# Attention and expert choice on one core: the first rows' load and transposes moved ahead in the setup

## The diff under test

x's first block is loaded between Wk and Wq instead of after Wv. Its statistics on DVE come right after the gate weights are centred, its 1/std on POOL ahead of the clearing of `vxh`, its normalisation first on ACT. PE transposes it between Wq's transposes and the values; ACT splits off the high part between two copies of Wq's transpose, DVE the low part before it copies the values. The values now go to the PSUM banks 2 and 3 of the keys (before: 6 and 7) and so wait for the keys' eviction. The transposes of the gate weights come ahead of fold 0 instead of behind it, fold 2 waits for the values' eviction, fold 6 for Wo's transposes instead of for the rows, and DVE's eight low parts of the values are spread over folds 4 to 7 instead of 5 to 7.

```diff
 def sp_setup(sp):
             sp.dma_start(wk_sb, ...)
+            sp.dma_start(XB[:, 0], x_blk[0]).then_inc(d_x[0], 16)
             sp.dma_start(wq_sb, ...)
             sp.dma_start(wv_sb, ...)
-            sp.dma_start(XB[:, 0], x_blk[0]).then_inc(d_x[0], 16)
 def pool_setup(pool):
+            pool_rstd1(pool, 0, 0)
             pool.memset(vxh[:].bitcast(F32), 0.0).then_inc(c_vx, 1)
-            pool_rstd1(pool, 0, 0)
             pool.wait_ge(p_kv, 2)
             pool.memset(vxl[:].bitcast(F32), 0.0).then_inc(c_vx, 1)
 def pe_setup(pe):
-            keys_or_values(wk_sb, 2)
+            keys_or_values(wk_sb)
             pe.wait_ge(d_wq, 16)
             ...
+            pe.wait_ge(a_xn, 1)
+            pe_xT(0)
             pe.wait_ge(d_wv, 16)
-            keys_or_values(wv_sb, 6)
+            pe.wait_ge(e_kv, 1)
+            keys_or_values(wv_sb)
+            pe.wait_ge(e_gcen, 1)
+            pe.wait_ge(v_xTl, 1)
+            for c in range(KD):
+                last = nc.tensor.transpose(ps[:, 6, c * E:(c + 1) * E], gw_sb[:, c * P:(c + 1) * P],
+                                           ident[0:E, 0:E])
+            last.then_inc(p_gwT, 1)
             for t in range(KD):
                 pe.wait_ge(e_wqT[t % 2], t // 2 + 1)
             terms = pe_gate_terms()
-            pe.wait_ge(e_kv, 1)
             for n in range(NA):
+                if n == 2:
+                    pe.wait_ge(e_kv, 2)
                 if n == 6:
-                    pe.wait_ge(v_xTl, 1)
+                    pe.wait_ge(e_woT, KD)
                 pe_fold(pe, n, terms if n >= 6 else None)
-                if n == 0:
-                    pe.wait_ge(e_gcen, 1)
-                    pe.wait_ge(e_kv, 2)
-                    for c in range(KD): ...      # the four transposes of gw_sb
-                if n == 4:
-                    pe.wait_ge(a_xn, 1)
-                    pe.wait_ge(e_woT, KD)
-                    pe_xT(0)
 def act_setup(act):
+            act_normalise(act, XB[:, 0], rs1, nb1, XN, g_nb1, a_xn, 0)
             wqT_even(0)
+            act_xTh(act, 0)
             wqT_even(2)
             for n in range(NA):
                 act_fold(act, n)
                 ...
-                if n == 1:
-                    act_normalise(act, XB[:, 0], rs1, nb1, XN, g_nb1, a_xn, 0)
-                if n == 4:
-                    act_xTh(act, 0)
 def dve_setup(dve):
             nc.vector.tensor_scalar(gw_sb[:], gw_sb[:], gw_mean[:], ...)
+            dve.wait_ge(d_x[0], 16)
+            stats(XB[:, 0], st1, v_st1)
+            dve.wait_ge(v_st1, 1)
+            aggregate(st1, mv1, v_mv1)
             ...
             for t in range(1, KD, 2): ...        # odd copies of Wq's transpose
-            dve.wait_ge(d_x[0], 16)
-            stats(XB[:, 0], st1, v_st1)
-            dve.wait_ge(v_st1, 1)
-            aggregate(st1, mv1, v_mv1)
+            dve_xTl(dve, 0)
             dve.wait_ge(p_kv, 2)
             nc.vector.tensor_copy(vxc[:]...,
-                                  ps[:, 6:8, 0:2 * B * J]).then_inc(e_kv, 1)
+                                  ps[:, 2:4, 0:2 * B * J]).then_inc(e_kv, 1)
             ...
                 if n == 4:
-                    dve_xTl(dve, 0)
-                if n == 5:
                     dve.wait_ge(c_vx, 2)
-                if n >= 5:
-                    for m in range(2 * KD * (n - 5) // 3, 2 * KD * (n - 4) // 3):
+                if n >= 4:
+                    for m in (2 * n - 8, 2 * n - 7):
                         dve.wait_ge(e_vxh, m + 1)
                         ...
```

More of the change, by code:

```diff
@@ L302, in pe_setup, with keys_or_values @@
             pe_warm(WARM[1])
-            def keys_or_values(w, bank):
+            def keys_or_values(w):
                 for t in range(KD):
                     for c in range(KC):
-                        last = nc.tensor.matmul(ps[:, bank + t // 2, (t % 2) * B * J:(t % 2 + 1) * B * J],
+                        last = nc.tensor.matmul(ps[:, 2 + t // 2, (t % 2) * B * J:(t % 2 + 1) * B * J],
                                                 w[:, c, t * P:(t + 1) * P],
```

## What the kernel has to compute

```python
# x (2,2048,512), ctx (2,77,384)
n = layernorm(x)
q, k, v = n @ Wq, ctx @ Wk, ctx @ Wv            # 8 heads of 64
x = x + softmax(q k^T / 8) v @ Wo + bo
n = layernorm(x)
probs = softmax(n @ gate_w^T)                   # 8 experts
g, m = top_k(probs of one expert over the rows, k=512)
x[m] += g * (gelu(n[m] @ w1[e]) @ w2[e])        # for every expert
```

## The kernel as it stood

| what | us |
|---|---|
| time, median of 3 runs | 1690.21 |
| lowest and highest | 1687.84, 1694.06 |
| the profiled execution's own time | 1687.66 |
| its span in the profile | 1685.9 |
| PE busy | 1668.4 (99%) |
| DVE busy | 1090.4 (65%) |
| ACT busy | 828.3 (49%) |
| POOL busy | 347.3 (21%) |

### Its profile

How to read it: one execution, slowest core, us unless ns; L and a number is a source line. 1 busy time by engine, 2 the same in 40 slices (tenths; PEclk the granted TensorE clock), 3 DMA queues, 4 the chain that set the end, 5 groups by cost and what they waited for, 6 DMA issues and landing times.

```text
span 1685.9 us, 23463 instructions
## 1 busy us (share of the span) xinstructions
PE 1668.4 (99%) x8732; PEld 1427.3 (85%) x8732; DVE 1090.4 (65%) x2010; ACT 828.3 (49%) x1931; POOL 347.3 (21%) x412
## 2 busy tenths in 40 slices
PE   8999999999999999999999999999999999999997
PEld 8999999878888888888888888888888888888886
DVE  7555697877766657655755575557555755675663
ACT  4778777633333334444644454445444544464441
POOL 3233234111121023300240034003400430041002
PEclk9999999999999999999999999999999999999999
DMA  3243436334335253511341135113411441142003
GB/s 132 76 138 113 150 126 219 120 125 125 125 91 177 62 146 110 141 51 50 76 125 51 50 76 125 51 50 81 120 50 51 86 115 51 51 88 63 25 1 50
DMA packets 76678, 156.40 MB, mean 93 GB/s; under 512 B 4461, under 2 KB 5641, under 8 KB 76569
## 3 DMA queue, kind: packets, MB, share of 16 engines
q1 hardware_dynamic: 62201, 121.36, 21.3%
q0 software_dynamic: 14336, 33.56, 10.1%
q10 hardware_dynamic: 32, 0.03, 0.0%
HBM read 121.38 MB, written 33.55 MB: 92 GB/s over the span
## 4 chain that ended last, share of the span: by engine, by line
PE 96%; ACT 1%; DVE 1%; DMA 1%; POOL 0%; issue 0%; POOLq 0%; SPq 0%
PE ps L2093 10%; PE ps L2091 10%; PE ps L2092 10%; PE ps L2071 9%; PE ps L2070 9%; PE ps L2069 9%; PE ps L1232 4%; PE ps L1234 4%; PE ps L1233 4%; PE ps L1982 4%; PE ps L1969 3%; PE ps L1971 3%; PE ps L1983 3%; PE ps L1984 3%; PE ps L1970 3%; PE ps L2028 1%
## 5 line engine op out<-in xcount | busy, mean ns | idle before, releaser
L2091 PE MATMUL ps<-v2h,hhS 128*128 128x512 f32 x768 | 300.5, 391 | 0.0
L2093 PE MATMUL ps<-v2h,hlS 128*128 128x512 f32 x768 | 298.9, 389 | 0.0
L2092 PE MATMUL ps<-v2l,hhS 128*128 128x512 f32 x768 | 298.9, 389 | 0.0
L2069 PE MATMUL ps<-Th,Wh 128*128 128x512 f32 x672 | 261.4, 389 | 0.0
L2070 PE MATMUL ps<-Tl,Wh 128*128 128x512 f32 x672 | 261.4, 389 | 0.0
L2071 PE MATMUL ps<-Th,Wl 128*128 128x512 f32 x672 | 261.4, 389 | 0.0
L1527 POOL DMA_INDIRECT out_dram<-YS,tok_idx x48 | 83.0, 1729 | 804.9 <-DVE YS L1891 796.5
L1673 ACT ACTIVATE v2h<-w_raw 128x512 fp32r<-128x512 f32 x96 | 57.5, 622 | 308.7 <-PE ps L2093 308.7
L1891 DVE SCALAR_TENSOR_TENSOR YS<-ps,tok_gate,YS 128x512 f32<-128x512 f32 x144 | 106.6, 749 | 132.2 <-PE ps L2093 132.2
L2093 PEld LDWEIGHTS ps<-v2h,hlS 128*128 128x128 f32 x768 | 144.2, 188 | 29.8
L2092 PEld LDWEIGHTS ps<-v2l,hhS 128*128 128x128 f32 x768 | 144.3, 188 | 29.4
(11 more groups left out here) (281 smaller groups left out, 3592.0 us busy)
## 6 DMA issues: line engine op xcount, KB each, us to landing
w_raw<-in_L_ffn_w_dram SPq DMA_DIRECT2D x80, 1024.0 KB, 5.6
XB<-in_x_dram SPq DMA_DIRECT2D x16, 512.0 KB, 4.1
XR<-in_x_dram SPq DMA_DIRECT2D x16, 512.0 KB, 6.3
out_dram<-X SPq DMA_DIRECT2D x16, 512.0 KB, 5.0
xn_rows<-XN SPq DMA_DIRECT2D x16, 512.0 KB, 5.6
w_raw<-in_L_xattn_Wq_dram SPq DMA_DIRECT2D x1, 1024.0 KB, 8.8
wo_sb<-in_L_xattn_Wo_dram SPq DMA_DIRECT2D x2, 512.0 KB, 12.0
w_raw<-in_L_xattn_Wk_dram SPq DMA_DIRECT2D x1, 768.0 KB, 5.4
```

The costliest lines, as they stand in the source:

```text
L2069: nc.tensor.matmul(ps[:, bank, :], wh, th, start=(idx in OPENS and k == 0), stop=False, **go_on)
L2091: nc.tensor.matmul(ps[:, bank, :], th, wh, start=(t == 0), stop=False)
L2092: nc.tensor.matmul(ps[:, bank, :], th, wl, start=False, stop=False)
L2093: last = nc.tensor.matmul(ps[:, bank, :], tl, wh, start=False, stop=(t == GF - 1))
```

## Forecast, written ahead of the run

The prediction took TensorE, busy 99% of the span, as the bound: minus 2.6 us of waits, plus 1.3 to 1.9 us for x's load ahead of Wq, gives 0.7 to 1.3 us saved. It forecast 1689.3 us, range 1685.5 to 1693.0.

## Timing with the edit

The kernel needs nearly the same time, 0.23% less.

| what | before, us | after, us |
|---|---|---|
| time, median of 20 runs each | 1687.76 | 1684.74 |
| lowest and highest of the 20 | 1686.27, 1694.06 | 1683.58, 1686.51 |
| profiled execution, its own time | 1687.66 | 1684.68 |
| its span | 1685.9 | 1683.0 |

The ratio is 0.9977 (95% interval 0.9971 to 0.9984): the kernel became faster by 2.7 to 4.9 us, 0.16% to 0.29%. The medians differ by 3.0 us, the two profiled spans by 2.9.

What follows compares the result with a forecast made beforehand.

Steps and rivals of the forecast that it cites:

- Two waits of 1.3 us would go: Setup on TensorE: waits before the rows' transposes and score fold 6, both put down to ACT's and DVE's splits; up to 2.6 us.
- x's 512 KB ahead of Wq would cost TensorE 1.3 to 1.9 us: Setup loads: x travelling ahead of Wq delays TensorE by 1.3 to 1.9 us, at the rates Wq and Wv came.
- The values' wait for the keys' eviction would be hidden: Setup: keys' eviction on DVE about 1.5 us later; TensorE still has 3.1 us of transposes, so no wait expected.
- TensorE's own work decides, and the gain is simply carried on behind the setup: Whole span: TensorE busy 99%, its own work unchanged; full behind the setup, so the 0.7 to 1.3 us gain carries on.
- The sum: Setup on TensorE: minus 2.6, plus 1.3 to 1.9, gives 0.7 to 1.3 us saved, perhaps a little less.
- The time and its range: Whole kernel: 1689.3 us, range 1685.5 to 1693.0; chance 0.96 of within 0.5%.

## Looking back

### Why the prediction was wrong

The change saves about 3 us of 1688, and the main cause is the one that was predicted: two standstills of TensorE in the setup are gone. In both profiles of the kernel before TensorE waited 1.3 us for the last pieces of Wo's transpose and 1.3 us for the low part of the transposed first rows; in both profiles of the changed kernel neither wait is there. The first scores begin at 31.57 and 31.29 us, before at 33.94 and 33.51: 2.2 to 2.4 us earlier. Counted from the start of Wq's transposes, which takes the loads out, they begin after 20.46 and 20.55 us, before after 23.37 and 23.48: 2.9 us less. The predicted time was 1689.3 us with a gain of 0.7 to 1.3 us; measured were 1684.74 us and a gain of 3.0 (medians of 20 runs each).

- **Two waits of 1.3 us would go.** They did, but the cause was half right. The prediction put both down to the splits of the rows among the folds' evictions, and for the first that was wrong. With x loaded and normalised early and the rows' transposes and splits left among the folds, the first wait fell to 0.4 us and the second stayed at 1.3: the first came mainly from the 1.5 us normalisation on ScalarE ahead of the folds' evictions. The second went only in the kernels in which the splits had moved too.
- **x's 512 KB ahead of Wq would cost TensorE 1.3 to 1.9 us.** This is the step that failed first: a term mis-sized. Wq's transposes began at 11.11 us, before at 10.57, so 0.54 us; in the second pair of profiles 0.71 (10.74 and 10.03). The five profiles with the early load have 10.74 to 11.11 us, the three with the late one 9.89 to 10.57, so even the two farthest apart differ by less than 1.3. With the load moved alone they began at 10.82, and the time was that of before (1687.79 and 1687.77 us). The prediction took its rate from the gaps between landings, as if nothing else moved in such a gap. But loads overlap in flight. The DMA's rates in the first 12 us, before, are in the last column, GB/s (ahead of it the granted clock and the DMA share; the columns in front are the engines' busy times):

```profile
2.00:4.00 2.00, 2.00 (x11) 2.00 (x10) 0.22 (x1) 1.05 (x1) 1.87 (x19) 1.00 0.79 218
4.00:6.00 2.00, 1.68 (x14) 1.13 (x13) 0.94 (x2) 0.00 (x0) 2.00 (x1) 1.00 1.00 322
6.00:8.00 2.00, 1.13 (x9) 1.16 (x10) 1.93 (x3) 0.00 (x0) 2.00 (x1) 1.00 0.92 324
8.00:10.00 2.00, 2.00 (x18) 2.00 (x16) 1.93 (x3) 0.00 (x0) 0.31 (x1) 1.00 1.05 409
10.00:12.00 2.00, 1.69 (x15) 1.46 (x15) 1.78 (x7) 0.60 (x1) 0.00 (x0) 1.00 1.04 390
```

  and after:

```profile
2.00:4.00 2.00, 2.00 (x12) 2.00 (x10) 0.23 (x1) 1.06 (x1) 1.81 (x18) 1.00 0.68 214
4.00:6.00 2.00, 1.89 (x12) 1.49 (x12) 0.40 (x1) 0.00 (x0) 0.00 (x0) 1.00 1.02 358
6.00:8.00 2.00, 1.76 (x14) 1.56 (x14) 1.43 (x4) 0.00 (x0) 0.00 (x0) 1.00 0.97 349
8.00:10.00 2.00, 2.00 (x16) 1.86 (x15) 1.70 (x5) 0.00 (x0) 0.01 (x1) 1.00 1.03 397
10.00:12.00 2.00, 0.98 (x9) 0.89 (x9) 1.90 (x6) 0.27 (x1) 1.84 (x6) 1.00 1.04 392
```

  Summed over these windows up to the start of Wq's transposes, some 2.77 MB had moved before and 3.07 MB after. What had to be there (context, Wk, Wq and the gate weights and bias, 2055 KB of 1024 bytes; after also x's 512) is 2.10 and 2.63 MB. So by this estimate 0.66 MB of later loads had gone ahead of Wq's last byte before, and 0.44 MB after. 0.52 MB more at 400 GB/s is 1.3 us; 0.22 MB less in front takes back 0.55, and the higher rates from 4 to 8 us (0.09 MB net up to 10 us) another 0.2: 0.5 us is left. That this comes out at the measured 0.54 us is no second proof, as the same profiles gave the bytes and the times; it says where the 1.3 us went. That the order of the loads made those rates is not shown. The Trainium skill, "DMA: Bandwidth & Descriptors", section "Queues, rings and completion order", says that completion is not in the order of issue of an engine. The sums here show bytes of later loads moving ahead of Wq's last one (0.66 and 0.44 MB); that a later load was complete before an earlier one, no run here shows.
- **The values' wait for the keys' eviction would be hidden.** Right: no wait stands ahead of the values, which began at 14.24 us right behind the rows' transposes. The eviction began 0.9 us later than before (11.29 and 10.40 us), where 1.5 had been expected.
- **TensorE's own work decides, and the gain is simply carried on behind the setup.** This failed too. Between the setup and the products with B the chain runs over VectorE, POOL and ScalarE, and TensorE waited 0.9 us for the exponentials there. The prediction read TensorE's row as full and left out the low parts of the values, eight on VectorE, which the change spreads over four folds instead of three. With the low parts alone put back behind three folds, the second rows' statistics began 0.86 us after the first scores instead of 0.38 or 0.39. Over the stretch from the first scores to the first product with B the four profiles at full clock with three low parts last took 30.21 to 30.26 us, the two with two 29.78 and 29.79: 0.45 us.
- **The sum.** 2.6 us of waits and 0.3 us more between the start of Wq's transposes and the first scores, less 0.5 for Wq, is 2.4 to the first scores; with 0.45 us on the chain, 2.8. The 0.3 us is the rest of the 2.9: the matmuls around the two waits, which now follow one another, take 0.4 us less besides the waits (folds 4 and 5 and the first two matmuls of fold 6: 2.80 us without the waits before, 2.37 after), and TensorE waits 0.2 for the normalised rows. The 2.8 is the difference of the first two profiles. In the second pair, 2.65 us were gained up to the first product with B (63.72 and 61.07 us) and 0.73 of it were gone when the experts began (308.42 and 306.50); the spans differ by 2.0. This need not be the change's doing: from the first product with B to the experts all eight profiles took either 244.7 us (five of them) or 245.4 to 245.5 (three), the kernel before once the one and once the other, the changed kernel twice the longer and, with the low parts put back, the shorter, with no wait of TensorE listed there. What makes this difference stays open; two profiles of one kernel can differ by 0.7 us there.
- **The time and its range.** The range of 1685.5 to 1693.0 us missed by 0.8 us, and more than half of the distance from 1689.3 to 1684.74 was the level and not the gain: the 1690.21 us it started from was the median of three runs, 20 runs of the same kernel have 1687.76. On two chips where clocks were listed, 20 of 69 executions of the kernel before took 1690.24 us or more, all at a mean granted clock of 0.995 or less; with the change it was 0 of 32 executions, and the slowest took 1686.51. This is why the ratio (3.9 us) exceeds the difference seen in the profiles; the 13 other runs of before have a median of 1687.14 us, 2.4 above that of after. What takes these executions away stays open. With the two waits of the kernel before filled with idle transposes 0 of 11 runs were among them, which would fit the removed standstills. But with the load alone moved, and both waits in place, it was 1 of 12, and with the normalisation moved too, one wait in place, 0 of 12, against 12 of 34 of before on the same chip. At that rate 1 or none of 12 comes about once in 24 times by chance. This speaks against the standstills as the only cause without settling it, and no profile of such an execution was had.

### What to carry to other kernels

Work for later that is put among evictions is free only as long as the buffers last; put it under a stretch in which the bounding engine works long on one thing (here 3.3 us of values) and its waits can vanish, as both did here. When a load is moved forward, don't price it at the rate that the gaps between landings give: part of what moves in such a gap is other loads' bytes. And follow the chain past the end of the stretch that is changed: where it leaves the full engine, a half microsecond on another engine counted in full here.

### What the runs showed of the hardware

TensorE's clock fell in the middle of uninterrupted work. In the changed kernel with the low parts put back, no wait of TensorE is listed from 13.3 us on up to the fall at 32.5 us, and in the window from 34 to 36 us the granted clock is 0.50 (1.2 GHz instead of 2.4); ahead of it stood 2 us of gate terms (matmuls of 8 columns, 29.6 to 31.5 us) and 1 us of scores, and it was at 1.00 again from 36 us. With the load moved alone the same was seen somewhat later (0.83, 0.50 and 0.82 in the windows from 34 to 40 us), the same kinds of work in front and the last listed wait, one of the two of 1.3 us, over at 28.5 us. The other six profiles have the same gate terms and no fall there (in all of them the clock is low only behind the last work), so what brings the fall stays open. The Trainium skill, "TensorE: Matmul & The Clock Gate", section "Part 1: The HAM clock gate (the "warmup" mystery)", has it that the low clock is the resting state and that activity releases it; the falls here came while the engine was listed as busy, so a busy share of 2.00 of 2.00 us does not show that the clock is safe.

The fall cost less than its own loss. In the first of the two, 13 matmuls of the scores followed one another every 0.26 us instead of every 0.14, which makes about 1.6 us. From the first scores to the first product with B these two profiles took 30.86 and 30.88 us, against 30.21 to 30.26 at full clock with the same order of low parts: 0.6 us. The wait of 0.9 us for the exponentials, in which TensorE would have stood still anyway, had gone from the list, and by this estimate that makes up the rest.
